# Grams in quarters between h1 steps and the last unit's picks, the first table in halves, the last tile's moves by chunk

## The diff under test

The first table is loaded in two halves from ScalarE's queue, and the first picks begin with the first half; 14 instead of 28 warm-up matmuls run ahead. The table of unit 2 that needs no room is loaded ahead of the dense rows, and the differences `make_lo` of unit 2 go between and behind one-hots of unit 1. The last unit's picks are made for 256 samples at a time (`pick_last`), side 0 in PSUM of the picks and side 1 in that of h1. Grams are issued in quarters (32 samples each) between picks of side 1 and between steps of h1, h2 is issued in two halves, each with an accumulation of its own, and the order of calls changes on three engines. The doubled columns of `xT` are copied by VectorE instead of ScalarE. For the last tile the moves are made by chunk (half a tile) right behind its merge, on both engines.

```diff
-WARMUPS = 28
+WARMUPS = 14
+GRAM_PARTS = 4
+LAST = NU - 1
...
-        h2_ps = [[gram_room[i][:, m, :] for m in range(K2)] for i in range(2)]
-        y_ps = [gram_room[i][0:1, 4, :] for i in range(2)]
+        h2_ps = [[gram_room[i][:, 4 * m, :] for m in range(K2)] for i in range(2)]
+        y_ps = [gram_room[i][0:1, 1, :] for i in range(2)]
+        last_ps = [[pick_ps[LAST % 2][:, n, 0:2 * TILE] for n in range(2)],
+                   [h1_ps[n][:, 0:2, :].rearrange("p t b -> p (t b)") for n in range(2)]]
...
+            if u == 2:
+                at = CHUNKS[i] - at
...
-            def load_tables(j):
-                for i in UNITS[j]:
-                    sp.dma_start(table_of(table, i),
-                                 picks[:, CHUNK_AT[i]:CHUNK_AT[i] + CHUNKS[i], :]).then_inc(table_in[i], 16)
+            def load_table(i):
+                if UNIT_OF[i] >= 2 and i != UNITS[2][0]:
+                    sp.wait_ge(lo_made, UNITS[UNIT_OF[i] - 2][-1] + 1)
+                sp.dma_start(table_of(table, i),
+                             picks[:, CHUNK_AT[i]:CHUNK_AT[i] + CHUNKS[i], :]).then_inc(table_in[i], 16)
             sp.dma_start(ids_sb[:, :, :], ids).then_inc(ids_in, 16)
             load_ids_row(0)
-            load_tables(0)
             load_ids_row(1)
-            load_tables(1)
+            for i in UNITS[1]:
+                load_table(i)
+            load_table(UNITS[2][0])
+            load_ids_row(2)
             sp.dma_start(dense[:, :, :], x.rearrange("(t p) d -> p t d", p=P)).then_inc(dense_in, 16)
-            for j in range(2, NU):
+            load_table(UNITS[2][1])
+            for j in range(3, NU):
                 load_ids_row(j)
-                sp.wait_ge(lo_made, UNITS[j - 2][-1] + 1)
-                load_tables(j)
+                for i in UNITS[j]:
+                    load_table(i)
...
-            def make_hi(j):
-                if j >= 2:
-                    act.wait_ge(chunk_taken, FIRST_CHUNK[j - 1])
-                for i in UNITS[j]:
-                    act.wait_ge(table_in[i], 16)
-                    nc.scalar.copy(table_of(table_hi, i), table_of(table, i)).then_inc(hi_made, 1)
...
+            def make_hi(i):
+                if UNIT_OF[i] >= 2 and i != UNITS[2][0]:
+                    act.wait_ge(chunk_taken, FIRST_CHUNK[UNIT_OF[i] - 1])
+                act.wait_ge(table_in[i], 16)
+                nc.scalar.copy(table_of(table_hi, i), table_of(table, i)).then_inc(hi_made, 1)
+            def load_first():
+                half = CHUNKS[0] // 2
+                act.dma_start(table_of(table, 0)[:, 0:half, :], picks[:, 0:half, :]).then_inc(half_in, 16)
+                act.dma_start(table_of(table, 0)[:, half:, :], picks[:, half:CHUNKS[0], :]).then_inc(table_in[0], 16)
+            def make_first_hi():
+                half = CHUNKS[0] // 2
+                act.wait_ge(half_in, 16)
+                nc.scalar.copy(table_of(table_hi, 0)[:, 0:half, :],
+                               table_of(table, 0)[:, 0:half, :]).then_inc(half_made, 1)
+                act.wait_ge(table_in[0], 16)
+                nc.scalar.copy(table_of(table_hi, 0)[:, half:, :],
+                               table_of(table, 0)[:, half:, :]).then_inc(hi_made, 1)
...
-            def make_twice():
-                act.wait_ge(pick_taken, UNIT_OF[TWICE - 1] + 1)
-                nc.scalar.copy(xT[:, :, FEATURES:SLOT], xT[:, :, 0:TWICE]).then_inc(twice_made, 1)
+            def take_last(side):
+                act.wait_ge(last_picked, side + 1)
+                a, n = UNITS[LAST][0], len(UNITS[LAST])
+                for f in range(n):
+                    last = nc.scalar.copy(xT[:, side * 2 * TILE:(side + 1) * 2 * TILE, a + f], last_ps[side][f])
+                last.then_inc(last_taken, 1)
...
+            def moves_of_chunk(t, chunk):
+                if chunk == 0:
+                    act.wait_ge(h1_ready, 2 * (t - 1))
+                act.wait_ge(merge_made, t * GRAM_CHUNKS + chunk + 1)
+                for s in range(QUAD):
+                    last = move_blocks(nc.scalar.copy, t, s, MOVES_S,
+                                       slice(chunk * CHUNK_GROUPS, (chunk + 1) * CHUNK_GROUPS))
+                if chunk == GRAM_CHUNKS - 1:
+                    last.then_inc(moved_s, 1)
...
                                          scale=1.0).then_inc(h1_made_s, 1)
-            make_hi(0)
+            load_first()
+            make_first_hi()
             act.wait_ge(row_f_made, 1)
             make_onehot(0)
             make_hi(1)
+            make_hi(2)
+            make_hi(3)
+            make_hi(4)
+            take_pick(0)
+            make_onehot(1)
             take_dense()
-            for j in range(1, NU):
-                if j + 1 < NU:
-                    make_hi(j + 1)
+            for j in range(2, LAST):
+                for i in UNITS[j + 1]:
+                    make_hi(i)
                 take_pick(j - 1)
                 make_onehot(j)
                 if j == 2:
...
             take_quad(3, 2)
             take_quad(3, 3)
             base(3, 0)
+            moves_of_chunk(3, 0)
             base(3, 1)
-            moves(3)
+            moves_of_chunk(3, 1)
...
+            def make_twice(tiles):
+                dve.wait_ge(pick_taken, UNIT_OF[TWICE - 1] + 1)
+                b = slice(tiles[0] * TILE, (tiles[-1] + 1) * TILE)
+                nc.vector.tensor_copy(xT[:, b, FEATURES:SLOT], xT[:, b, 0:TWICE]).then_inc(twice_made, 1)
...
             make_lo(1)
             make_lo(2)
-            for j in range(1, NU):
+            for c in (2, 3, 4):
+                make_onehot(1, c)
+            make_lo(3)
+            for c in (5, 6):
+                make_onehot(1, c)
+            make_lo(4)
+            for j in range(2, NU):
                 for c in range(UNIT_CHUNKS[j]):
-                    if c != BY_S and (j, c) not in ((1, 0), (1, 1)):
+                    if c != BY_S:
                         make_onehot(j, c)
                     if j + 1 < NU and c == 4:
                         for i in UNITS[j + 1]:
                             make_lo(i)
+            make_twice((0,))
+            make_twice((1,))
+            make_twice((2, 3))
...
-            take_h2(2)
+            take_h2(2, 0)
+            merge(3, 0)
+            moves_of_chunk(3, 0)
+            take_h2(2, 1)
+            merge(3, 1)
+            moves_of_chunk(3, 1)
             take_y(2)
-            merge(3, 0)
-            merge(3, 1)
-            moves(3)
             take_h1(3)
-            take_h2(3)
...
             def pick_alone():
-                pe.wait_ge(hi_made, 1)
                 for c in range(CHUNKS[0]):
+                    if c == 0:
+                        pe.wait_ge(half_made, 1)
+                    if c == CHUNKS[0] // 2:
+                        pe.wait_ge(hi_made, 1)
                     onehot_there(0, c)
                     nc.tensor.matmul(pick_ps[0][:, 0, :], table_of(table_hi, 0)[:, c, :], onehot[:, c, 0:BATCH],
                                      start=(c == 0), stop=False)
...
+            def pick_last(side, chunks):
+                j = LAST
+                if side == 0 and chunks[0] == 0:
+                    pe.wait_ge(pick_taken, j - 1)
+                    pe.wait_ge(hi_made, UNITS[j][-1] + 1)
+                    pe.wait_ge(lo_made, UNITS[j][-1] + 1)
+                for c in chunks:
+                    onehot_there(j, c)
+                    q = FIRST_CHUNK[j] + c
+                    for n in width(j, c):
+                        i = UNITS[j][n]
+                        b = n * BATCH + side * 2 * TILE
+                        for part, tab in enumerate((table_hi, table_lo)):
+                            last = nc.tensor.matmul(last_ps[side][n], table_of(tab, i)[:, c, :],
+                                                    onehot[:, q % OH_RING, b:b + 2 * TILE],
+                                                    start=(c == 0 and part == 0),
+                                                    stop=(c == CHUNKS[i] - 1 and part == 1))
+                if chunks[-1] == UNIT_CHUNKS[j] - 1:
+                    last.then_inc(last_picked, 1)
...
-            def gram_half(t, chunk):
-                if chunk == 0:
+            def gram_part(t, part):
+                if part == 0:
                     pe.wait_ge(quad_taken, t * NQ + NQ)
+                    pe.wait_ge(last_taken, t // 2 + 1)
+                    pe.wait_ge(twice_made, min(t, 2) + 1)
                     if t == 0:
-                        pe.wait_ge(pick_taken, NU)
+                        pe.wait_ge(pick_taken, LAST)
                         pe.wait_ge(dense_taken, 1)
-                        pe.wait_ge(twice_made, 1)
-                if t >= 2 and chunk == 0:
-                    pe.wait_ge(merge_made, (t - 1) * GRAM_CHUNKS)
-                    pe.wait_ge(h2_made, K2 * (t - 1))
-                    pe.wait_ge(y_taken, t - 1)
-                for n in range(CHUNK_GROUPS):
```

(201 more changed lines are left out.)

## What the kernel has to compute

```python
e = jnp.stack([tbl_f[ids[:, f]] for f in range(26)], axis=1)      # 512 x 26 x 128; tables of 1000 to 125000 rows
combined = jnp.concatenate([e, r_dense_x[:, None, :]], axis=1)    # 512 x 27 x 128
z = jnp.einsum('bfd,bgd->bfg', combined, combined)[:, TRIU_I, TRIU_J]   # the 351 pairs above the diagonal
h = jnp.concatenate([z, r_dense_x], axis=1)                       # 512 x 479
h = jnp.maximum(h @ W_top1 + b_top1, 0.0)                         # 479 x 512
h = jnp.maximum(h @ W_top2 + b_top2, 0.0)                         # 512 x 256
y = h @ W_top3                                                    # 256 x 1
```

## The kernel as it stood

| | |
|---|---|
| time, median of 3 runs (lowest, highest) | 120.47 us (119.24, 120.66) |
| profiled execution: its own time; span of its trace | 120.25 us; 118.1 us |
| TensorE matmul busy | 101.1 us (86%) |
| chain of waits: TensorE; "issue"; ScalarE; VectorE | 82%; 8%; 5%; 3% |
| VectorE, ScalarE, GpSimd busy | 51%, 49%, 54% |
| weight load of a pick (line 577), mean | 188 ns |
| 60 indirect gathers of GpSimd, busy; mean | 62.8 us; 1047 ns |
| granted TensorE clock, 91 to 98 us; all other stretches | 0.76; 1.00 |

### Its profile

How to read it: one execution, slowest core, us unless ns; L and a number is a source line. 1 busy time by engine, 2 the same in 40 slices (tenths; PEclk the granted TensorE clock), 3 DMA queues, 4 the chain that set the end, 5 groups by cost and what they waited for, 6 DMA issues and landing times.

```text
span 118.1 us, 3579 instructions
## 1 busy us (share of the span) xinstructions
PE 101.1 (86%) x1558; PEld 87.8 (74%) x1558; DVE 59.8 (51%) x126; ACT 58.0 (49%) x97; POOL 63.6 (54%) x67
## 2 busy tenths in 40 slices
PE   4999996999999999999687699998982999456782
PEld 4999884888888888888466598797862997446870
DVE  0199859999789799920012533822135023107023
ACT  4065399299399694699321714804119023106120
POOL 2778768786777777777677777777300000000000
PEclk9999999999999999999999999999999589999999
DMA  1799999997911227932121121121100000000000
GB/s 55 217 411 362 387 397 389 395 384 203 357 47 51 60 53 248 351 79 60 44 67 54 51 67 50 44 72 44 50 6 0 0 0 6 0 6 0 6 0 1
DMA packets 6834, 14.97 MB, mean 127 GB/s; under 512 B 2146, under 2 KB 3170, under 8 KB 6819
## 3 DMA queue, kind: packets, MB, share of 16 engines
q1 hardware_dynamic: 4898, 10.82, 26.0%
q0 software_dynamic: 1920, 3.94, 11.6%
HBM read 14.75 MB, written 0.00 MB: 125 GB/s over the span
## 4 chain that ended last, share of the span: by engine, by line
PE 82%; issue 8%; ACT 5%; DVE 3%; POOL 0%; DVEq 0%; POOLq 0%; ACTq 0%
PE gram L577 32%; PE gram L618 11%; PE h_ps L638 11%; PE tr L668 8%; PE gram L654 7%; PE tr L598 5%; ACT table L299 4%; PE h_ps L630 4%; PE gram L661 2%; PE gram L555 2%; PE gram L559 2%; DVE onehot L441 1%; DVE table L455 1%; DVE off L490 1%; ACT table L359 1%
## 5 line engine op out<-in xcount | busy, mean ns | idle before, releaser
L281 POOL DMA_INDIRECT rows<-in_tbl_dram,ids_sb x60 | 62.8, 1047 | 19.3 <-issue 17.7
L577 PE MATMUL gram<-onehot,table_hi 128*128 128x512 f32 x84 | 33.3, 397 | 1.2 <-DVE onehot L441 1.2
L577 PE MATMUL gram<-onehot,table_lo 128*128 128x512 f32 x84 | 32.8, 391 | 0.0
L441 DVE TENSOR_SCALAR onehot<-ids_row,row_of 128x1024 fp32r<-128x1024 int32 (+1 forms) x46 | 28.4, 685 | 4.3 <-DMA ids_row<-in_ids_picked_dram 4.3
L618 PE MATMUL gram<-xT 128*32 128x27 f32 x1024 | 13.2, 195 | 7.5 <-issue 6.6
L577 PEld LDWEIGHTS gram<-onehot,table_hi 128*128 128x128 f32 x84 | 15.8, 188 | 4.8 <-DVE onehot L441 1.6
L618 PEld LDWEIGHTS gram<-xT 128*32 128x32 f32 x1024 | 11.2, 109 | 9.9 <-issue 8.2
L577 PEld LDWEIGHTS gram<-onehot,table_lo 128*128 128x128 f32 x84 | 15.8, 188 | 3.2
L311 ACT CAST table_hi<-table 128x1024 fp32r<-128x1024 f32 (+1 forms) x11 | 11.7, 1094 | 11.5 <-DMA table<-in_picks_dram 6.2
L638 PE MATMUL h_ps<-table 128*128 128x128 f32 x96 | 13.1, 300 | 3.9 <-ACT table L299 3.9
L455 DVE COPY_PREDICATED table<-second_sb,gram 128x192 f32<-128x192 int32 x8 | 2.9, 368 | 26.8 <-ACT table L359 26.8
(11 more groups left out here) (31 smaller groups left out, 68.8 us busy)
## 6 DMA issues: line engine op xcount, KB each, us to landing
table<-in_picks_dram SPq DMA_DIRECT2D x9, 512.0 KB, 7.1
ids_row<-in_ids_picked_dram SPq DMA_DIRECT2D x5, 512.0 KB, 8.8
table<-in_picks_dram SPq DMA_DIRECT2D x2, 640.0 KB, 6.6
table<-in_w_dram SPq DMA_DIRECT2D x1, 1024.0 KB, 5.5
rows<-in_tbl_dram,ids_sb POOLq DMA_INDIRECT x60, 4.0
table<-in_w_dram SPq DMA_DIRECT2D x1, 512.0 KB
ids_row<-in_ids_picked_dram SPq DMA_DIRECT2D x1, 256.0 KB, 4.3
dense<-in_x_dram SPq DMA_DIRECT2D x1, 256.0 KB, 8.8
```

What stands on the lines that cost most here:

```text
L281: nc.gpsimd.indirect_dma_start(rows[:, t % 2, i, :], None, tables[GATHERED[i]], bass.IndirectOffsetOnAxis(ap=ids_sb[:, t, GATHERED[i]:GATH ...
L441: nc.vector.tensor_scalar(onehot[:, q % OH_RING, cols], ids_row[:, a + cols.start:a + cols.stop], row_of[:, c:c + 1], None, ALU.is_equal). ...
L577: last = nc.tensor.matmul(pick_ps[j % 2][:, n, :], table_of(tab, i)[:, c, :], onehot[:, q % OH_RING, n * BATCH:(n + 1) * BATCH], start=(c ...
```

## Measured

Run time went down by 3.4%.

The kernel after takes 116.04 us (median of four executions, 115.55 to 117.00) against 120.47: a ratio of 0.966, 95% interval 0.957 to 0.976. It is faster by 4.4 us, where 9.0 were forecast, and lies 0.5 us above the range. The profiled execution took 115.66 us, with a span of 113.8 us.

What follows compares the result with a forecast made beforehand. TensorE was taken to bound the kernel, with 82% of the span in the chain of waits. The sum 120.5 - 1 + 0.8 - 2.5 - 4 - 2 is 111.8; expected 111.5 us, range 108.0 to 115.5 us.

Steps and rivals of the forecast that it cites:

- The forecast for that rest: Everything behind the start: gram stops 2.5 us gained, tile 2 4, tile 3 2, and 0.8 lost in the last picks.
- The start: Pick 1's stop of 1.16 us for a one-hot, behind two table differences, should go: 1 us gained.
- the prediction's way to a slower kernel: Short picks cost whole weight loads, gram stops stay, idle TensorE lowers pick 1's clock: 123.5 us; slower had chance 0.04.
- Grams between picks: Grams of tiles 0 and 1, in quarters between picks and h1 steps: most of 3.3 us of stops go, 2.5 gained.
- The last picks: Last unit's picks as 72 matmuls of 256 columns instead of 36 of 512: 9.0 instead of 8.20 us, 0.8 lost.
- The rival: Each of 72 short picks costs a whole 188 ns weight load, 13.5 instead of 8.2 us; part of slower, chance 0.04.
- two other losses: In the 123.5 us case: the gram stops stay, and TensorE idle at the dense rows runs pick 1 at lower clock.
- Tile 2: h2 of tile 1, quads and a dense step cover the 2.44 us wait for moves; 24 matmuls took 4.45, not 2.92: 4 gained.
- Tile 3: Moves, half made early, end sooner than in the 1.50 us wait; grams no longer wait for the last quad: 2 us gained.

## Review

### Why the prediction was right about the direction and wrong about the size

**The main cause.** The kernel went from 120.47 to 116.04 us because everything behind the start gave 6.4% (with the old start put back it took 112.77 us, a ratio of 0.936), of which the new start (the other order of loads, the first table in halves and 14 warm-ups fewer) took 3.0% back. The forecast for that rest was 7.7 us (2.5, 4 and 2 gained, 0.8 lost), and 6.4% of 120.47 are 7.7 us; but the agreement is luck: tile 2's order alone gave 0.6 us instead of 4, the interleaving 3.9 instead of 2.5. The largest single gain that was isolated is that the last unit's second half of picks runs between gram quarters: with those picks ahead of the grams the kernel took 119.68 us, hardly less than the 119.85 us of the kernel before timed beside it.

**The start was the step that failed.** I counted 1 us gained from a VectorE wait of 1.16 us that goes away; with its old form put back the kernel was about 3.6 us faster, so it costs that much. The wait did go. But I looked at pick 1 alone. With the first table's halves issued beside the ids, the ids land later, the first gather begins at 4.34 instead of 2.85 us, and TensorE stops 0.87 us at 32 us for gathered rows that had been in time before. The dense rows, which I had seen to come late, leave TensorE idle for 1.70 us, and pick 1 begins at 15.34 instead of 14.38 us, where I had expected it hardly earlier. In two of the four traces with the new loads the granted clock was low in pick 1 behind this idle time (means of 0.78 from 15.3 to 23 us and 0.64 from 15.3 to 20 us), as the prediction's way to a slower kernel had it; in the other two it was not. In three traces with this start the picks of the fifth unit ended 1.2 us later in the mean than in four with the old loads. The larger part shows later: in the trace with the whole start put back those picks ended 0.8 us earlier than in that of the kernel after, but h2 of tile 0 began 2.5 us earlier, because an "issue" stop of 1.59 us among tile 1's grams, with matmuls at a low clock behind it, had become stops of 0.54 and 0.22 us at the full clock. Putting back only the loads gave 113.91 us, only the 28 warm-ups 114.33 us: each carries part, and the division is open.

**Grams between picks: right remedy, too small.** I forecast 2.5 us from stops of 3.3 us; undoing the interleaving alone cost 3.9 us (ratio 0.999 instead of 0.966). I took those stops for something that tiny matmuls suffer. What they are was shown by a shift: with nothing changed but 28 matmul records more ahead, a stop that had stood behind 59 gram matmuls stood behind 31, and with only the loads changed it stayed at 59. TensorE's instructions come in blocks of 128 matmuls with their weight loads, and a stop comes where 128 were done faster than the next block arrived; three times two stops in a row let TensorE go on 3.5 to 4.1 us apart (62.81 to 66.95, 79.61 to 83.61 with the old start, 98.93 to 102.48 with the new). Two gram quarters of 64 take 1.6 us; picks of 120 ns beside them fill up the rest usefully: the five quarters in a row stopped for 0.76 and 2.00 us, the interleaved ones once for 1.59. The Trainium skill, page "Runtime: NRT & Kernel Launch", section "Instruction fetch mechanics", says that an engine's instructions are refilled in blocks of 256 while the current one runs, at a cost that is mostly hidden. The traces agree on the block and not on hidden: 0.2 to 2.0 us a stop here.

**The last picks: right.** I estimated 9.0 us for 72 short matmuls instead of 8.20 for 36 long ones. The first 36 took 4.31 us, 120 ns each, so 8.6 for all. The rival, a whole weight load of 188 ns for each, did not come; no sum stands behind the 123.5 us that it was given together with two other losses.

**Tile 2: oversized.** I forecast 4 us from a wait of 2.44 us and a slow clock behind it that cost 1.5. Its order alone gave 0.6 us (ratio 0.995, 0.990 to 1.000). The moves are covered as I said, but VectorE does them ahead of h2's eviction, so y waits twice for 0.9 us; and the slow clock that I read from one trace is not in every execution of the kernel before: 7 of 19 had a mean granted clock of 1.00.

**Tile 3: about right in size, not shown.** I forecast 2 us. The stops inside its grams shrank from 2.90 to 1.77 us, and from the last gram to the first pair step it took 3.11 instead of 3.48 us: 1.5 us. But most of that are stops for instructions, which go with where a block ends: with the same order of tile 3 they summed to 2.13 to 2.32 us in three other traces with 14 warm-ups, and to 0.30 and 0.31 us in the two with 28. Moves of half a tile hardly pay, since on ScalarE one took 0.23 us where a whole one took 0.27. No run took this part alone.

**What stays open.** The terms so measured (3.6 lost at the start, 3.9 gained by interleaving, 0.4 lost in short picks, 0.6 and 1.5 gained in tiles 2 and 3) make 2.0 us of the 4.4; the other 2.4 come from parts together, and no run separates them. They are differences of single runs and traces, and the 1.5 us of tile 3 above all may belong to where the blocks end. Nor is it settled when a stop lowers the clock. Behind stops of 1.59 and 2.00 us it fell to the lower level, 1.2 GHz, for some microseconds; behind 1.54 us in the kernel with tile 2's order alone, and behind 1.50 us with the old start, it stayed at 2.4 GHz, and so it did behind 1.61 us with the old loads, so the length of the stop alone does not decide.

### What to carry to other kernels

An "issue" stop that falls every 128 matmuls is a late block of instructions: spread tiny matmuls among long ones so that each 128 hold as much work as the blocks are apart (some 4 us here), and test it by adding a few matmuls far ahead and looking whether the stop moves by as many. Earlier loads are not free: here two loads issued beside that of the indices put the first gather off by 1.5 us, and TensorE paid for it 28 us later. A few instructions more or fewer far ahead also move every later block end, so a change is judged by its time and not by the one stop that it removes. Before counting a removed wait as gained, read what stands next on the engine that now does the covered work, and time the part alone.

### What the runs showed of the hardware

Instruction traffic is to be seen: the profile's page has 12 instruction packets of 0.20 MB in all, about 17 KB each. In the kernel after, the packets near 62.3, 96.6 and 100.1 us ran 2.3 to 2.5 us before TensorE went on at 64.84, 98.93 and 102.48 us. The length of a stop varied between 0.33 and 1.59 us at the same place of the same order with different loads: with the old loads and 14 warm-ups the packet ran near 61.0 instead of 62.3 us and TensorE went on at 63.36 instead of 64.84 us. Why the packet came earlier, no run shows. Halving the columns of an fp32r matmul from 512 to 256 took its interval from 228 to 120 ns, with a new weight load each time.
